# All remainders of the shared unit's inner rows on VectorE, and new orders of work on four engines

**Profiler page.** The page is one execution under the profiler, slowest core; times in us unless marked ns, Lnnn a source line. Parts: engine busy times, 40 slices in busy tenths (PEclk is TensorE's granted clock), DMA queues, the critical chain, the costliest instruction groups (busy, mean ns, idle before and its releaser), DMA issues.

```text
span 685.8 us, 14163 instructions
## 1 busy us (share of the span) xinstructions
PE 624.2 (91%) x3300; PEld 504.2 (74%) x3300; DVE 550.1 (80%) x1902; ACT 477.5 (70%) x1177; POOL 421.5 (61%) x378
## 2 busy tenths in 40 slices
PE   2879999999999999975599999999999899999990
PEld 2657888888888888753488888888888677777760
DVE  4569999999999988885187878777876499999993
ACT  3778998999999999642276666666666466666661
POOL 3455888888888888878115767676767533333331
PEclk9989999999999999998599999999999999999996
DMA  6811222222224000100213331332110222222221
GB/s 197 336 47 59 80 79 78 77 77 77 77 72 183 10 8 10 37 23 3 87 31 110 101 98 59 108 107 90 64 38 32 86 101 79 85 88 92 92 92 46
DMA packets 30053, 55.16 MB, mean 80 GB/s; under 512 B 6396, under 2 KB 13708, under 8 KB 30012
## 3 DMA queue, kind: packets, MB, share of 16 engines
q1 hardware_dynamic: 23356, 44.13, 19.2%
q0 software_dynamic: 6656, 10.57, 4.4%
HBM read 26.17 MB, written 31.78 MB: 84 GB/s over the span
## 4 chain that ended last, share of the span: by engine, by line
PE 38%; DVE 4%; issue 4%; ACT 2%; POOL 2%; DVEq 1%; DMA 0%; POOLq 0%; ACTq 0%
PE bank L1997 8%; PE bank L1998 8%; PE bank L1999 8%; PE bank L2064 3%; PE bank L2066 3%; PE bank L2065 3%; DVE z L1912 2%; PE bank L1992 1%; PE bank L2032 1%; DVE hid L1883 1%; ACT t_squares L1706 1%; POOL routed_y L1447 1%; DVE z L1902 1%; ACT y_t L1680 1%; PE bank L2093 0%
## 5 line engine op out<-in xcount | busy, mean ns | idle before, releaser
L417 POOL DMA_INDIRECT slot_x<-a_wide,a_slot_now x128 | 135.6, 1059 | 33.1 <-issue 30.9
L1447 POOL DMA_INDIRECT routed_y<-y_rows,dest x80 | 90.6, 1132 | 22.5 <-issue 17.9
L1627 ACT ACTIVATE gated<-bank 128x512 f32<-128x512 f32 (+1 forms) x96 | 50.6, 527 | 60.0 <-PE bank L1999 58.3
L1811 DVE TENSOR_TENSOR hid<-gated,bank 128x512 f32<-128x512 f32 (+1 forms) x96 | 57.1, 595 | 40.7 <-PE bank L1999 30.7
L1744 POOL TENSOR_TENSOR h_lo<-hid,h_hi 128x512 fp32r<-128x512 f32 (+1 forms) x32 | 32.6, 1017 | 66.0 <-ACT h_hi L1634 62.9
L1997 PE MATMUL bank<-xf_hi,xf_lo 128*128 128x512 f32 (+1 forms) x192 | 71.2, 371 | 1.4 <-DVE xf_lo L1802 1.4
L1771 POOL TENSOR_TENSOR h_lo<-hid,h_hi 128x512 fp32r<-128x512 f32 x24 | 33.6, 1398 | 63.3 <-ACT h_hi L1680 63.3
L1998 PE MATMUL bank<-xf_lo,xf_hi 128*128 128x512 f32 (+1 forms) x192 | 69.0, 359 | 0.0
L1999 PE MATMUL bank<-xf_hi 128*128 128x512 f32 (+1 forms) x192 | 68.9, 359 | 0.0
L1687 ACT ACTIVATE gated<-bank 128x512 f32<-128x512 f32 x64 | 37.9, 592 | 38.1 <-PE bank L2066 37.9
L1141 PE MATMUL bank<-xf_hi,s_lo 128*128 (+1 forms) x128 | 56.2, 439 | 2.8 <-DVE a_wide L1024 1.9
(11 more groups left out here) (219 smaller groups left out, 1980.3 us busy)
## 6 DMA issues: line engine op xcount, KB each, us to landing
routed_y<-shared SPq DMA_DIRECT2D x16, 512.0 KB
routed<-routed_y SPq DMA_DIRECT2D x16, 512.0 KB, 3.4
slot_x<-a_wide SPq DMA_DIRECT2D x10, 524.0 KB, 5.9
xg<-slot_x SPq DMA_DIRECT2D x16, 262.0 KB, 2.7
res<-x SPq DMA_DIRECT2D x16, 256.0 KB, 2.9
out<-fin SPq DMA_DIRECT2D x16, 256.0 KB, 2.0
slot_x<-a_wide,a_slot_now POOLq DMA_INDIRECT x128
raw<-rg SPq DMA_DIRECT2D x8, 256.0 KB, 3.2
```

Source lines behind the costliest of these rows:

```text
L417: g.indirect_dma_start(out=slot_x, out_offset=bass.IndirectOffsetOnAxis(ap=slot_now[q][:, c:c + 1], axis=0), in_=row_of(xf[q], c % J), in_ ...
L1447: g.indirect_dma_start(out=routed_y, out_offset=bass.IndirectOffsetOnAxis(ap=dest[k][:, j:j + 1], axis=0), in_=y_rows[k % 2][:, j * H:(j + ...
L1811: v.tensor_tensor(hid[c % 2][:, 0:n], gated[c % 2][:, 0:n], up_ps[c % 2][:, 0:n], ALU.mult).then_inc(R["r_hid"], 1)
```

**Starting point.**

| what | value |
|---|---|
| time, median of 3 | 687.69 us (685.91 to 687.92) |
| the profiled execution's own time | 687.56 us |
| its span | 685.8 us |
| mean granted TensorE clock | 0.971 |
| busy share of the span: TensorE, VectorE, ScalarE, GpSimd | 91%, 80%, 70%, 61% |
| the first stage's steady stretch, by the timeline | about 53 to 290 us |
| first load of an expert's rows starts at | 331.57 us |

**Task.**

```python
x = x + layernorm(attn(layernorm(x)))     # 16 heads of 8: silu(q) @ (softmax(k)^T @ v), layernorm, gate, output matrix
x = x + layernorm(ffn(layernorm(x)))

def ffn(x):                               # 8 experts, the best 2 per row, capacity 1.25 * T / 8
    routed = scatter_add(weight * (silu(xg @ rg) * (xg @ ru)) @ rd)   # xg: rows gathered per expert, inner width 512
    shared = (silu(x @ sg) * (x @ su)) @ sd                           # every row, inner width 1024
    return shared + routed
```

**Change tried.** GpSimd's part in `low` is dropped, and with it the second semaphore: VectorE makes all four remainders of a step. `step` of GpSimd, ScalarE, VectorE and TensorE is reordered, with some work moved to a step later or earlier; ScalarE's new order is not shown. `steps` writes out two more steps ahead of its loop, which begins one round later, and one more step behind it. Some waits that the new orders imply are kept only outside the loop, and others are taken into it.

```diff
-            POOL_LOWS = (3,)
             def low_ready(eng, m, c):
                 m, c = (m, c) if c >= 0 else (m - 1, c + CS)
-                own = [x for x in range(4) if (x in POOL_LOWS) == (c % 4 in POOL_LOWS)]
-                need(eng, S["hlo_p" if c % 4 in POOL_LOWS else "hlo_v"],
-                     m * (2 * len(own)) + c // 4 * len(own) + own.index(c % 4) + 1)
+                need(eng, S["hlo"], m * CS + c + 1)
 
             def steps(fori, step):
-                for i in range(-2, 4):
+                for i in range(-2, 6):
                     step(i // 2, i, i % 2)
-                with fori(2, (B - 2) // 2) as h:
+                with fori(3, (B - 2) // 2) as h:
                     step(h, h * 2, 0)
                     step(h, h * 2 + 1, 1)
-                for i in range(B - 2, B + 4):
+                for i in range(B - 2, B + 5):
                     step(i // 2, i, i % 2)
...
             # GpSimd
-                def low(m, c):
-                    g.wait_ge(S["hhi"], m * CS + c + 1)
-                    need(g, S["down"], m * CS + c - RING + 1)
-                    g.tensor_tensor(h_lo[c % RING][:, :], hid[c % 2], h_hi[c % RING][:, :].bitcast(F32),
-                                    ALU.subtract).then_inc(S["hlo_p"], 1)
...
                 def step(h, i, q):
+                    if live(3):
+                        scatter(i - 3, (q - 3) % 2, (3, 4))
+                    if live_x(-2):
+                        power_x(i + 2)
+                    if live(3):
+                        scatter(i - 3, (q - 3) % 2, (5,))
...
                     if live(0):
                         power_out(i)
                     if live(3):
-                        scatter(i - 3, (q - 3) % 2, (7,))
+                        scatter(i - 3, (q - 3) % 2, (6, 7))
...
                     if live(1):
                         power_res(i - 1)
-                    if live_x(-2):
-                        power_x(i + 2)
                     if live(2):
-                        scatter(i - 2, (q - 2) % 2, (0, 1))
+                        scatter(i - 2, (q - 2) % 2, (0,))
...
                     if live(2):
-                        scatter(i - 2, (q - 2) % 2, (2,))
+                        scatter(i - 2, (q - 2) % 2, (1, 2))
...
                     if live(0):
                         power_y(i)
-                    if live(2):
-                        scatter(i - 2, (q - 2) % 2, (3, 4, 5))
-                        low(*chunk(2, 3))
...
-                    if live(2):
-                        scatter(i - 2, (q - 2) % 2, (6,))
...
             # VectorE: the new order, of which only the shared unit and the way to the slots are shown
+                    if live(4):
+                        hidden(*chunk(4, 1))
+                        slots_of(i - 4, (q - 4) % 2)
...
+                    if live(3):
+                        features(i - 3, h + (q - 3) // 2, (q - 3) % 2)
...
+                        low(*chunk(4, 0))
...
+                        hidden(*chunk(4, 2))
...
+                        low(*chunk(4, 1))
...
+                        hidden(*chunk(4, 3))
...
+                        low(*chunk(4, 2))
...
+                        hidden(*chunk(3, 0))
...
+                        low(*chunk(4, 3))
+                    if live(3):
+                        places_of(i - 3)
...
                         pick_places(i - 3)
...
             # TensorE: the new order without its conditions
+                    down(*chunk(4, 3)); logits(i - 2); up(*chunk(3, 3))
                     shared_rows; turn_xn(i + 1); logits_in_rows(i - 2); attended(i)
+                    gate(*chunk(2, 0)); keys(i + 1); down(*chunk(3, 0)); queries(i + 1); down(*chunk(3, 1))
+                    up(*chunk(2, 0)); gate(*chunk(2, 1)); ranks(i - 2); turn_output(i); up(*chunk(2, 1))
+                    gating(i + 1); gate(*chunk(2, 2)); output_bias(i); up(*chunk(2, 2))
+                    turn_exp(i + 1); projected(i); turn_features(i - 1); weighted_x(i + 1)
+                    down(*chunk(3, 2)); gate(*chunk(2, 3)); key_values(i + 1)
```

More of the change, by code:

```diff
@@ L234, in build @@
                      "placed picked slotf slot_now dls tanh_w wts "
-                     "gate up silu hid hhi hlo_v hlo_p down yt yr_ps yr").split()
+                     "gate up silu hid hhi hlo down yt yr_ps yr").split()
             S = {n: sem(n) for n in names}
@@ L395, in power_x @@
                 def power_x(b):
+                    ready(g, "dls", b - 4)
+                    ready(g, "xn", b)
                     ready(g, "ve1", b + 1)
                     if isinstance(b, int):
-                        ready(g, "dls", b - 4)
-                        ready(g, "xn", b)
                         ready(g, "ve2", b - 3)
                     g.tensor_tensor(rs[:, :], ve[:, :], mhalf[:, 0:2 * J], ALU.pow).then_inc(S["rs12"], 1)
-                def low(m, c):
-                    g.wait_ge(S["hhi"], m * CS + c + 1)
-                    need(g, S["down"], m * CS + c - RING + 1)
-                    g.tensor_tensor(h_lo[c % RING][:, :], hid[c % 2], h_hi[c % RING][:, :].bitcast(F32),
-                                    ALU.subtract).then_inc(S["hlo_p"], 1)
                 def scatter(b, q, cs):
@@ L428, in step @@
                     live, live_x, first, last_of, chunk = turns(h, i, q)
+                    if live(3):
[4 more added lines that the diff above has]
+                        scatter(i - 3, (q - 3) % 2, (5,))
+                    if first(2):
+                        low_shared(1)
                     if live(0):
@@ L431, in step @@
                     if live(3):
-                        scatter(i - 3, (q - 3) % 2, (7,))
+                        scatter(i - 3, (q - 3) % 2, (6, 7))
+                    if first(2):
+                        low_shared(2)
                     if live(1):
                         power_res(i - 1)
-                    if live_x(-2):
-                        power_x(i + 2)
                     if live(2):
-                        scatter(i - 2, (q - 2) % 2, (0, 1))
+                        scatter(i - 2, (q - 2) % 2, (0,))
                     if first(0):
-                        low_shared(1)
+                        low_shared(0)
                     if live(2):
-                        scatter(i - 2, (q - 2) % 2, (2,))
-                    if first(-1):
-                        low_shared(0)
+                        scatter(i - 2, (q - 2) % 2, (1, 2))
                     if live(0):
                         power_y(i)
-                    if live(2):
-                        scatter(i - 2, (q - 2) % 2, (3, 4, 5))
-                        low(*chunk(2, 3))
-                    if first(0):
-                        low_shared(2)
-                    if live(2):
-                        scatter(i - 2, (q - 2) % 2, (6,))
                 g.wait_ge(S["ident"], 9)
@@ L599, in step @@
                     live, live_x, first, last_of, chunk = turns(h, i, q)
[L600 to L605, removed]
                     if live(3):
                         silu(*chunk(3, 3))
[L608 to L618, removed]
                     if live(-1):
@@ L622, in step @@
                         round_weights()
+                    if first(2):
+                        high_shared(2)
+                    if live(3):
+                        high(*chunk(3, 2))
                     if live(4):
@@ L625, in step @@
                             shared_in(h + (q - 4) // 2)
-                    if live(2):
-                        silu(*chunk(2, 0))
                     if live(0):
@@ L631, in step @@
                         output_bias_high()
+                    if live(3):
+                        high(*chunk(3, 3))
+                    if first(0):
+                        high_shared(1)
+                    if live(2):
+                        silu(*chunk(2, 0))
+                    if live(-1):
+                        exponent(i + 1)
+                    if live(2):
+                        silu(*chunk(2, 1))
+                    if live(0):
+                        affine_out(i)
                     if live(2):
                         high(*chunk(2, 0))
[L634 to L641, removed]
                     if live(-1):
@@ L645, in step @@
                         high(*chunk(2, 1))
+                        silu(*chunk(2, 2))
                     if live(-1):
                         exp_in(i + 1)
-                    if live(2):
-                        silu(*chunk(2, 2))
+                    if live(3):
+                        weight_tanh(i - 3)
                     if live(0):
@@ L653, in step @@
                         features_high(i - 1)
+                    if live(-1):
+                        gate_tanh(i + 1, (q + 1) % 2)
+                    if live(-2):
+                        normalise_x(i + 2)
+                    if live(3):
+                        if last_of(3):
+                            shared_out(h + (q - 3) // 2)
```

(190 more changed lines are left out.)

**Predicted.** The prediction took TensorE to bound the attention stage's steady stretch; -3.45 us at the stage's end, +0.3 for VectorE's extra remainder and +1.4 for slips gave about -1.8 us, so 685.9 us, between 681.5 and 692.

**Effect.** The edit cost 1.7% of the run time.

The kernel takes 697.87 us (696.16 to 703.17), 1.0171 times the time before (95% interval 1.015 to 1.0193; the two medians alone differ by 1.5%): slower by about 10 us, above the range of the forecast. The profiled execution took 696.56 us, with a span of 694.8 us. The first load of an expert's rows starts at 340.78 us against 331.57, so the loss of 9.2 us lies in the first stage.

The account below looks back on a forecast made before the run.

Parts of the forecast that it names:

- TensorE binds the steady stretch before: Attention stage while samples stream: TensorE is the bound, busy 100.00 of 100.00 us between 100 and 200 us.
- The new orders leave TensorE its work and breaks: Steady stretch: TensorE keeps its matmuls and the same four breaks between kinds of matmul, so little can be gained there.
- VectorE comes to 17.1 of 17.29 us, which fits: Steady stretch: up to 0.68 us more per sample on VectorE still fits, with hardly 0.2 us to spare.
- VectorE's fuller order slips by 0.1 us a sample, 1.4 us in all: Steady stretch: allowance for VectorE's small slack, 0.1 us in some 14 samples, +1.4 us.
- The strongest way to the other side: Steady stretch: VectorE becomes the bound, 17.6 us a sample, costing 5 us over 16 samples, about 690 us; slower 0.30.
- The moved work: Each sample: takes 1.33 us from GpSimd, which nobody waits for there, and gives VectorE up to 0.68 us more.
- A gain of 3.45 us at the stage's end: End of the attention stage: VectorE's 2.17 us wait and GpSimd's last remainder of 1.28 us both go, -3.45 us.
- 0.1 to 0.7 us had been allowed for the remainder in VectorE's own order: Stage's end: one more remainder in VectorE's order gives back some 0.1 to 0.7 us, entered as +0.3.

**Why the prediction was wrong.**

The main cause of the 10 us: in the new orders ScalarE's exponent, with a load of ScalarE's function table of 1.28 us on either side, stands ahead of the shared unit's second `silu`, and VectorE has only 3.1 us of work between the key bias (which it makes, and which the exponent waits for) and the product that this `silu` feeds. It then works about 13.8 us in one piece to the next key bias. The two parts, 4.4 us from the key bias through the exponent and `silu` to that product and 13.8 us from there to the next key bias, make a loop of 18.2 us a sample, against the 17.15 us that TensorE needs. With those table loads alone taken out (and the keys' softmax not computed) a sample fell from 18.19 to 17.14 us, and the kernel to 684.46 us.

Point by point:

- *TensorE binds the steady stretch before.* Right, with little to spare. Without the exponent's table loads the old kernel took 686.89 us, the same as before within the interval; a sample fell only from 17.29 to 17.15 us.
- *The new orders leave TensorE its work and breaks.* Right: with the exponent's table loads taken out of either, a sample takes 17.14 us in the new orders and 17.15 us in the old ones.
- *VectorE comes to 17.1 of 17.29 us, which fits.* Right as a load. In the new orders without the table loads it was busy 183.88 of 190 us, and TensorE did not slow down.
- *VectorE's fuller order slips by 0.1 us a sample, 1.4 us in all.* This is the step that failed: it was 0.90 us, 10.8 us over twelve samples. I added up each engine's load and took it that orders could be kept as tight as the old ones; I did not follow the new orders around, from an engine's result through the others back to the same engine. ScalarE's part of the diff, which is not among the lines shown, had what was needed: `silu(*chunk(2, 1))` stood ahead of the exponent and now stands behind it, and VectorE's `hidden(*chunk(4, 1))` is the first product that needs it. The table loads are in the trace before, at 1.28 us each.
- *The strongest way to the other side: VectorE at 99% with waits on ScalarE of 0.3 to 0.5 us, 690 us.* The right pair of engines and the wrong size: the wait was 1.08 to 1.34 us a sample, and VectorE was at 92.5%, not 99%.
- *The moved work.* It has a price of its own. With the old orders and all remainders on VectorE, placed in time for TensorE, a sample took 17.74 us and the kernel 690.44 us, 1.0043 times before. So in the old orders the moved remainder alone costs 0.45 us a sample, half of the 0.90; the new orders are slower by as much again. Giving that remainder back to GpSimd in the new orders won nothing, 18.31 us a sample, but there an operation of VectorE was held up by it.
- *A gain of 3.45 us at the stage's end: 1.28 us for GpSimd's last remainder among the last scatters, 2.17 us for VectorE's wait for a remainder ahead of the last slots.* Half right. From the last sample's slots to the load of rows it takes 14.09 us instead of 16.73, 2.64 us gained. With chunk 3's remainder alone put back on GpSimd in the new orders this took 15.28 us, so the remainder is worth 1.19 us of it. By the timelines another 0.90 us came with GpSimd's new order, where an inverse root of 1.69 us no longer stands between the slots and the first scatter behind them (1.04 us apart instead of 1.94). But VectorE's wait of 2.17 us ahead of those slots was replaced by others, where 0.1 to 0.7 us had been allowed for the remainder in VectorE's own order: from the slots of the sample before to the last ones it takes 15.33 us (311.36 to 326.69) against 14.20 (300.64 to 314.84). The timeline of the kernel after shows two waits there:

```profile
313.15 1.12 DVE L871 TENSOR_SCALAR a_wide<-res,a_mv,a_rs 128x128 f32<-128x128 f32 x4 [1.63 <-DMA slot_x<-a_wide,a_slot_now]
...
320.68 0.22 DVE L905 TENSOR_REDUCE a_lg<-bank 128x32 f32<-128x64 f32 x1 [3.45 <-PE bank L1337]
```

The first is new and waits for an earlier sample's scatter; the second, for TensorE's turned logits, was 1.08 us before. TensorE's clock has a part in the second: TensorE was busy for only 0.94 us between 311 and 314 us, and then its granted clock was 0.69 until 317 us and 0.81 until 321 us, with matmuls of 128x512 at first 0.43 us apart, as at the lower of its two levels (1.2 and 2.4 GHz); in the same place of the kernel before, 300 to 308 us, it was 1.00, with such matmuls 0.23 us apart. The net gain of the end is 2.64 - 1.13 = 1.5 us. Counted by the samples' slots, the kernel after is 1.3 us late at the first sample's (62.66 against 61.34 us) and loses 9.4 us from there to the last but one; less the 1.5 us, that is the 9.2 us at the load of rows.

In the kernel after the exponent starts at 150.18 us, 1.30 us behind the start of its table load of 1.28 us. The second load starts at 150.97 us, 0.02 us behind the end of ScalarE's read of the exponent's sum, and `silu` starts 1.29 us behind it. The Trainium skill's page "ScalarE: Activation LUTs", section "What ACT_TABLE_LOAD costs", gives 1283 ns for the load and about as much again for a drain at each switch to a different function set, so the two switches would take about 5.3 us, an estimate from the page's figures. The trace agrees with the load and shows no such drain: the two switches take 2.59 us, and the measurement decides.

What was not tried: an order of ScalarE with this `silu` ahead of the exponent again and the other engines' new orders fitted to it. So it is open whether the new arrangement can beat the old one with its softmax computed.

**What to carry to other kernels.**

When all engines run fixed orders that repeat, a closed path through several of them can set the time of a round, and not the largest load: here 18.2 us, where TensorE, the engine with the most work, needs 17.15. Before a reorder is judged by busy shares, take each wait that crosses engines and follow it around until it comes back to the same instruction of the next round; a long operation of an engine with time to spare, such as ScalarE's table load, lengthens such a path. Without the two loads, 2.56 us in all, a sample here fell by 1.05 us, to where TensorE binds. An operation moved away from a full engine helps only if the place it goes to does not hold up the first engine, and only if it leaves the path that binds.

**What the runs showed of the hardware that I had not expected.**

GpSimd's subtraction of 128x512 held up two small operations of VectorE until it ended. The addition of a constant on 128x4 float32 took 1.20 us instead of 0.16 when it started 0.13 us behind GpSimd's remainder of 1.29 us, and ended within 0.04 us of its end; an addition of two tiles of 128x32 bf16 took 1.09 us instead of 0.19 beside a remainder of 1.28 us. Not every operation was held up: the key bias on 128x1, begun 0.04 us behind the same remainder as the latter, took 0.26 us, as in the kernel after. Such a hold-up undid the move of a remainder from VectorE to GpSimd: in the new orders with chunk 1's remainder on GpSimd a sample took 18.80 us instead of 18.19.

The Trainium skill's page "SBUF — State Buffer", section "Who interferes with whom", says that GpSimd and VectorE share a pair of ports, that VectorE's `tensor_scalar` in a two-port mode contends for it, that its operations with two inputs in SBUF do so with a GpSimd instruction that reads SBUF, and that whichever comes second blocks for the other's whole instruction. Both rows agree with it in that each operation ends when GpSimd's does. The addition of two tiles has both inputs in SBUF; the addition of a constant is a `tensor_scalar`, and that it ran in a two-port mode is not shown here.
